# Moving the load of gated rows, the later chunk's landing, the residual input and the statistics in a layer-norm, gated-recurrence and expert kernel

**Profiler page.** One profiled execution on the slowest core, in us unless ns is written; L12 is line 12 of the kernel. 1 busy time (PEld: TensorE's weight loads), 2 busy tenths in 40 slices (PEclk: granted clock), 3 DMA queues, 4 the chain that ended last, 5 costly groups with the idle time before them and its releaser, 6 DMA issues.

```text
span 1711.3 us, 22926 instructions; the slowest of 8 cores (1681.1 to 1711.3 us)
## 1 busy us (share of the span) xinstructions
PE 1604.1 (94%) x7360; PEld 729.9 (43%) x7360; DVE 965.4 (56%) x1027; ACT 699.6 (41%) x960; POOL 784.1 (46%) x414
## 2 busy tenths in 40 slices
PE   7879998989898989799896999999999999999997
PEld 3334543444343434344342445444444444444443
DVE  1783536656675747466673534364655546464555
ACT  3544352434435353435334223535353534344442
POOL 1694443335565536455553434453534343444431
PEclk9989999999999999999998999999999999999999
DMA  8101246635546554435369813423232333233341
GB/s 264 36 25 50 87 108 165 174 96 150 149 141 166 137 157 129 134 109 145 118 186 267 278 38 99 136 87 124 87 123 98 112 99 111 99 111 109 113 124 50
DMA packets 109589, 213.55 MB, mean 125 GB/s; under 512 B 10528, under 2 KB 51872, under 8 KB 107680
## 3 DMA queue, kind: packets, MB, share of 16 engines
q1 hardware_dynamic: 81584, 157.38, 30.3%
q10 hardware_dynamic: 27888, 54.71, 11.8%
HBM read 176.40 MB, written 35.65 MB: 124 GB/s over the span
## 4 chain that ended last, share of the span: by engine, by line
PE 70%; DMA 8%; DVE 6%; issue 6%; ACT 4%; POOL 4%; ACTq 1%; SPq 0%; DVEq 0%; POOLq 0%
PE pb L714 59%; PE pb L663 7%; DMA ring<-hgd 4%; DMA xs<-xd 2%; PE pb L733 2%; POOL pa L1388 1%; PE pb L726 1%; POOL ring L1388 1%; DMA xd<-pa 1%; ACT ring L1031 1%; DMA pa<-x 1%; PE pb L747 1%; ACT pa L887 1%; DMA xs<-xT 1%; PE pb L639 1%
## 5 line engine op out<-in xcount | busy, mean ns | idle before, releaser
L714 PE MATMUL pb<-xs,ring 128*128 128x512 f16 x6048 | 1329.8, 381 | 23.1 <-DMA xs<-xd 11.7
L1388 POOL TENSOR_TENSOR ring<-wf,ring 128x1024 bf16<-128x1024 f32 x244 | 562.8, 2311 | 769.2 <-ACT ring L1031 768.0
L714 PEld LDWEIGHTS pb<-xs,ring 128*128 128x128 bf16 x6048 | 593.2, 98 | 742.7 <-issue 42.7
L1031 ACT ACTIVATE ring<-wf 128x1024 bf16<-128x1024 f32 x244 | 254.5, 1047 | 210.5 <-DVE wf L1197 66.6
L1061 DVE TENSOR_TENSOR ch<-ch,pb 128x512 f32<-128x512 f32 x96 | 65.7, 684 | 290.3 <-PE pb L714 226.0
L663 PE MATMUL pb<-ring,btb 128*128 128x512 bf16 x768 | 187.1, 396 | 37.7 <-DMA ring<-hgd 37.7
L820 ACT ACTIVATE ch<-pb 128x512 f32<-128x512 f32 x104 | 61.6, 593 | 278.1 <-PE pb L714 258.9
L663 PEld LDWEIGHTS pb<-ring,btb 128*128 128x128 bf16 x768 | 77.1, 101 | 137.8 <-issue 55.3
L1085 DVE TENSOR_TENSOR ch<-ch 128x512 f32<-128x512 f32 x64 | 61.9, 966 | 62.3 <-ACT ch L847 57.3
L1388 POOL TENSOR_TENSOR pa<-pa 128x512 f16<-128x512 f32 x64 | 81.0, 1284 | 29.3 <-ACT pa L887 29.3
L1164 DVE TENSOR_TENSOR wf<-wf 128x1024 f32<-128x1024 f32 x34 | 64.7, 1903 | 46.0 <-POOL ring L1388 33.6
(11 more groups left out here) (115 smaller groups left out, 959.9 us busy)
## 6 DMA issues: line engine op xcount, KB each, us to landing
wf<-wu SPq DMA_DIRECT2D x142, 512.0 KB, 5.0
ring<-hgd ACTq DMA_DIRECT2D x64, 512.0 KB, 4.8
out<-ch SPq DMA_DIRECT2D x64, 256.0 KB, 3.2
ch<-xT SPq DMA_DIRECT2D x62, 256.0 KB, 7.0
xd<-pa SPq DMA_DIRECT2D x112, 128.0 KB, 3.8
xs<-xd SPq DMA_DIRECT2D x14, 1024.0 KB, 20.5
aux<-btu SPq DMA_DIRECT2D x32, 256.0 KB, 5.5
pa<-x ACTq DMA_DIRECT2D x32, 256.0 KB, 6.0
```

The lines of the kernel that those rows point to most:

```text
L714: mm = tensor.matmul(bank[b][:], w[:, ks(kt)], xc(j, kt, lo_x), start=(start and kt == 0 and n == 0), stop=(stop and kt == 7 and n == 2), ...
L1031: scalar.activation(hilo(i)[0], wb[ROLE[c, u][SOURCE[name]]], AF.Copy).then_inc(act_w.up("hi", i), 1)
L1388: pool.tensor_tensor(dst, src, hi, ALU.subtract).then_inc(mark.up(*key_of), 1)
```

**Old kernel.**

- runs, us: 1704.37, 1712.24, 1973.19; median 1712.24
- the profiled execution's own time, us: 1712.82
- its span (slowest core, core 4), us: 1711.3
- spans of the 8 cores, us: 1681.1 to 1711.3
- mean granted TensorE clock, core 4: 0.976
- TensorE busy: 1604.1 us, 94%
- VectorE, ScalarE, GpSimd busy: 56%, 41%, 46%
- hardware DMA queues, share of 16 engines: 30.3% and 11.8%

**Task.**

```python
xn = layernorm(x)                                  # x: (8, 2048, 2048), over the channels
r = sigmoid(einsum('bsd,hd->bsh', xn, Wa) + ba)
i = sigmoid(einsum('bsd,hd->bsh', xn, Wx) + bx)
a = exp(-8 * softplus(-Lam) * r)
u = sqrt(1 - a**2) * (i * xn)
h = a * h + u                                      # scan along the positions
# expert branch: top-1 of 8 experts, rank 64
p = softmax(xn @ Wr.T + br)                        # e = argmax, w = max
y = B[e] @ (A[e] @ xn) / 64 * w
out = x + h + y
```

**Modification.** The load of an H item's gated rows becomes a step of its own (`fetch`), placed at the head of the item. The landing of a tile is issued by GpSimd instead of ScalarE, after the tile before is split. The residual input of an odd unit is issued at P7 instead of P6. The statistics' loads and sums are spaced by 3/4 of an item instead of 6/7 and the loads begin one item earlier, and what follows them begins three items earlier. The spread matmuls stand two and three items behind the diagonals instead of one and two; the second half's diagonals stand two items earlier than before.

```diff
     for n in range(32):
-        put(before, q + n * 6 // 7, "later load", n)
-        put(after, q + n * 6 // 7 + 1, "later sum", n)
-    put(after, q + 28, "roots")
-    for hh, q in ((0, q + 29), (1, q + 79)):
+        put(before, q + n * 3 // 4 - 1, "later load", n)
+        put(after, q + n * 3 // 4 + 1, "later sum", n)
+    put(after, q + 25, "roots")
+    for hh, q in ((0, q + 26), (1, q + 77)):
         put(after, q, "diagonals", hh)
-        put(before, q + 1, "spread", hh, 0)
-        put(before, q + 2, "spread", hh, 1)
-        put(before, q + 3, "land", 8 * hh)
+        put(before, q + 2, "spread", hh, 0)
+        put(before, q + 3, "spread", hh, 1)
+        put(before, q + 4, "land", 8 * hh)
         for kt in range(8):
-            r, s = q + 5 + 6 * kt, 8 * hh + kt
+            r, s = q + 6 + 6 * kt, 8 * hh + kt
...
             if kt < 7:
-                put(before, r + 4, "land", s + 1)
+                put(after, r + 3, "land", s + 1)
...
     def item(q):
+        add(("fetch", q + LA))
         add(("combine", q + LA + 1))
...
     # sync_program, post
-            elif u % 2 == 1 and name == "P6":
+            elif u % 2 == 1 and name == "P7":
                 for blk in range(4 if c else 2):
                     q.wait_ge(*rt_before(c, hp, blk))
                     residual(c, hp, blk)
...
     # scalar_program; the step "land" goes to pool_program
-            elif k == "land":
...
-                for tb in range(2):
-                    col = 1024 + tb * 512 + hh * 256
-                    src = xT[:, col:col + 256].rearrange("(h k p) n -> k p h n", h=2, k=8)
-                    scalar.dma_start(tiles(2 * tb, 1), src[kt]).then_inc(
-                        land_in[tb].up("land", s, by=16), 16)
...
+            elif k == "fetch":
+                i = a[0]
+                if i >= NP or ITEMS[i][2][0] != "H":
+                    continue
+                c, kb = ITEMS[i][0], int(ITEMS[i][2][1])
+                q.wait_ge(used(i - NR))
+                q.wait_ge(*[hg_out[m % 2][c, m] for m in range(8) if GATED[m][1] == kb])
+                scalar.dma_start(ring[i % NR][:], hgd[c, kb]).then_inc(
+                    hg_in[i % NR].up(i, by=16), 16)
             elif k == "prep":
...
                 if name[0] == "H":
-                    kb = int(name[1])
-                    q.wait_ge(*[hg_out[m % 2][c, m] for m in range(8) if GATED[m][1] == kb])
-                    scalar.dma_start(ring[i % NR][:], hgd[c, kb]).then_inc(
-                        hg_in[i % NR].up(i, by=16), 16)
                     continue
...
     # pool_program
+            elif k == "land":
+                s = a[0]
+                hh, kt = s // 8, s % 8
+                if kt == 0:
+                    q.wait_ge(pe_spread[hh, 1])
+                else:
+                    q.wait_ge(*[done["pair", s - 1, m] for m in (2, 3)
+                                for done in (act_x, pool_x)])
+                for tb in range(2):
+                    col = 1024 + tb * 512 + hh * 256
+                    src = xT[:, col:col + 256].rearrange("(h k p) n -> k p h n", h=2, k=8)
+                    pool.dma_start(tiles(2 * tb, 1), src[kt]).then_inc(
+                        land_in[tb].up("land", s, by=16), 16)
```

**Forecast.** The prediction took TensorE, busy 94% of the span, to bound the kernel. From 1712 us it took 30 us at the gated rows and 10 us at the spread, added 6 us lost: 1678 us, range 1655 to 1706.

**Effect.** New time over old: 0.9886, so faster.

The changed kernel took 1687.75 us in the median (1686.63 to 1688.91), against 1706.25 us before: ratio 0.9886, 95% interval 0.9856 to 0.9915. So the gain is about 20 us, where 34 us were forecast.

What follows compares the result with a forecast made beforehand.

Steps and rivals of the forecast that it cites:

- 30 us gained at the gated rows: TensorE's wait for gated rows, 37.7 us on the slowest core: the earlier load leaves 8 us, so 30 us gained.
- 6 us lost: GpSimd's 32 added issues delaying its weight halves, denser statistics and a possibly later landing: 6 us lost together.
- the way to the other side: GpSimd issues at 3 us each hold weight halves and builds back, ending near 1750 us; slower by over 2%: 0.07.
- 10 us gained at the spread: TensorE's waits before the spread matmuls, 8.1 and 6.4 us: one item later, about 5 us twice, gains 10 us.

**Why the prediction was right on the direction and wrong on the main term.**

**The main cause.** The gain comes from the schedule of statistics, spread matmuls and builds: the loads and sums of the statistics closer together, what follows them three items earlier, and the spread matmuls one item later behind their diagonals. With that alone in the old kernel the time was 1689.39 us against 1707.11 us (ratio 0.9895, interval 0.9877 to 0.9914); the whole change beside it on the same chip took 1687.03 us (0.988, 0.9863 to 0.9897). So about 18 of the 20 us are the schedule's. The mean of the eight cores fell by 13.6 us, and the cores came closer together, 13.3 us from the fastest to the slowest instead of 23.2 us (means over the executions), which gives the slowest core the rest. The early load, the landing on GpSimd and the late residual add 2.4 us on top of the schedule, less than the two intervals can tell from nothing. Without the schedule the same three were worth 8 us (1698.65 us against 1706.49 us, ratio 0.9955, interval 0.9935 to 0.9975): what the two parts save overlaps.

**"30 us gained at the gated rows" is the step that failed.** The prediction took the 37.7 us that the slowest core waits for gated rows, left 8 us, and counted the rest as time. It was right about why the rows came late: with the load put ahead of the other issues, and nothing else changed, the mean wait for rows fell from 24.4 to 2.6 us. But the time fell by only 3 us (ratio 0.9981), because the waits for the weights' halves rose from 11.1 to 24.2 us and those for VectorE's sums from 5.9 to 13.2 us; all waits together went from 82.0 to 81.4 us. Moving only the landing from ScalarE to GpSimd did nearly the same: rows 4.8 us, halves 20.9 us, sums 13.3 us, ratio 0.9985. Two different edits with one result point to what they share, the stop that went, and not to a cost of either. In this stretch VectorE, ScalarE and GpSimd prepare the next chunk beside the weights, and they are late as well. The stop at the rows would then have given them time to catch up, so that without it TensorE comes sooner to the next thing that is not ready. That these engines' work is the limit is what the waits point to; no run made that work smaller, so it is argued and not shown.

The prediction also put most of the 30 us between the slowest and the fastest core down to this wait. With the load moved ahead, when no core waited over 5.1 us for rows, the cores still lay 21.3 us apart (mean of nine executions, 23.8 us before).

**"6 us lost" was mis-sized, and for a wrong reason.** The new waits of the changed kernel on its slowest core are 29.7 us (halves 10.1 to 23.6 us, sums 1.4 to 17.6 us). The loss was put down to GpSimd's 32 issues, to denser statistics and to later landings. But most of the new waits come as soon as the rows' wait goes, also with the landing left on ScalarE. Of the 10.1 us for low halves, which the prediction placed beside the second chunk's data, 9.2 us fall before 200 us, where they stayed; in the stretch itself that wait went from 0.9 to 14.4 us. An issue on GpSimd took 0.722 us, and the landing alone moved to GpSimd gave a ratio of 0.9985 (interval 0.9964 to 1.0006). So the way to the other side, 3 us for each issue and a time of 1750 us, was a guess that no row carried, and it did not come.

**"10 us gained at the spread" was right in the wait.** It fell from 14.5 to 3.8 us on the slowest core, 10.7 us, and behind the first wait there were about 2.1 us more, as the granted clock stood at 0.50 (1.2 GHz) after 6.45 us of idleness and the next matmuls ran slow. Why did this wait pay and the other not? With the schedule alone the spread's 10.4 us (mean) did not come back in full: halves and sums rose by 13.5 us, but the rows' wait fell by 10.5 us and the reload's by 4.1 us as well, and the total fell by 11.8 us. The schedule changes when the helpers' work is due, not only who is waited for; that is a reading of these totals, and no run tested it.

**What stays open.** How the 18 us divide within the schedule is known only in part. The whole change with the spread matmuls one item sooner waited there 10.6 us instead of 3.8 us and took 1703.72 us, on a chip where the schedule alone took 1694.94 us and the kernel before 1716.12 us. So that one item would be worth about 9 us, provided that the three other edits cost nothing there. The earlier statistics and the builds' place among the items were not tried apart, nor was the residual's move by itself.

**The sum.** Most of the gain was forecast at the rows (-30 us), where the three edits beside the schedule measure about -2 us on top of it, and -10 us at the spread, where the schedule measures -18 us. The two errors went opposite ways. The sum also started from 1712 us, where the median before is 1706.25 us. So the gain was missed by some 14 us, 34 us forecast against 20 us, and the time by 10 us; that 1678 us lay so near 1688 us, and inside the range, is in part luck. One reading of the page before was wrong without harm to the sum: TensorE was said never to wait in the second half of the slices, but the 22nd slice reads 6, and the slowest core waits 17.6 us behind 855 us, 11.7 us of it for the reload of the later chunk.

**What to carry to other kernels.**

A wait in the list of waits is worth its length only if what comes behind it is ready: before counting it, look whether the other engines' work for the next steps would have been done by then, since a stop at one place hides their lateness. Taking one wait away alone and comparing the total of all waits, not the one line, shows whether time was saved or only renamed, where the totals differ by more than two executions of one kernel do (here up to 6 us). Where background work shares engines with the main stream, moving its steps among the items was worth more here than issuing their transfers sooner.

**What the runs showed of the hardware.**

The landing's DMA issued by GpSimd landed no later than issued by ScalarE. GpSimd's issue line in the changed kernel, with the times from issue to landing, of core 7:

```profile
L1416 POOL DMA_DIRECT2D pa<-xT x32: 722/722/845, 358.4 to 835.2; - x32
...
DMA to landing us min/median/max: 3.6/5.8/11.7
```

ScalarE's issue of the same transfer took 0.460 us (median, up to 1.612 us) before and landed in 7.4 us (median); with the landing alone moved to GpSimd the median was 6.3 us. The Trainium skill, page "DMA: Bandwidth & Descriptors", section "Issuing engine by pattern", calls the scalar and sync path generally faster: so it is in the issue (0.460 against 0.722 us), not in the landing here. The same bytes also moved in fewer packets: the 32 landings, 8.39 MB, took 2560 packets on GpSimd's queue, and ScalarE's queue had 8704 packets and 8.39 MB less than before (27888 and 54.71 MB to 19184 and 46.32 MB).

VectorE's subtraction of two SBUF tiles could be several times longer beside GpSimd's. VectorE's busy time rose from 965.4 to 1010.4 us with the same 1027 instructions (each on the slowest core; 995.3 us with the schedule alone and 979.0 us with the landing alone on GpSimd). The longest case in the changed kernel, core 7, timeline (start us, us):

```profile
458.39 5.47 DVE L1163 TENSOR_TENSOR wf<-wf 128x1024 f32<-128x1024 f32 x1
458.55 4.22 POOL L1381 TENSOR_TENSOR ring<-wf,ring 128x1024 bf16<-128x1024 f32 x2
```

The same VectorE instruction takes 1.21 us at its shortest and 1.22 us in the median of 34; 5.47 us is about that and the 4.22 us of GpSimd's two instructions together. The Trainium skill, page "SBUF — State Buffer", section "Who interferes with whom", says that a VectorE instruction with two SBUF inputs contends with a GpSimd instruction that reads SBUF, and that the order of issue, not the shape of the operation, decides who is blocked. The length agrees. The order does not, by these starts: VectorE's is 0.16 us earlier, and it is VectorE that was held; but spans on GpSimd are rough.
